# Reordering the per-engine work of one pipeline step in a fused xLSTM and mixture-of-experts block

**Profiler page.** How to read it: one execution, slowest core, us unless ns; L and a number is a source line. 1 busy time by engine, 2 the same in 40 slices (tenths; PEclk the granted TensorE clock), 3 DMA queues, 4 the chain that set the end, 5 groups by cost and what they waited for, 6 DMA issues and landing times. The chain is left out here.

```text
span 2058.7 us, 36471 instructions
## 1 busy us (share of the span) xinstructions
PE 1576.1 (77%) x10371; PEld 1267.1 (62%) x10371; DVE 1316.2 (64%) x4076; ACT 839.7 (41%) x2062; POOL 953.9 (46%) x945
## 2 busy tenths in 40 slices
PE   2698888888888888888888888888739998886000
PEld 1476677776677676677676777676627776665000
DVE  4477777777777777877778777777653333444222
ACT  1544554444554444554444455444215554443000
POOL 1224444455544455554455554445350004777676
PEclk8799988999999889999899899899859999999555
DMA  3432222322222322222322222222133435665333
GB/s 93 151 114 93 83 93 93 114 93 91 88 97 83 113 93 98 91 97 84 123 82 99 90 89 93 103 103 91 37 92 131 134 132 173 204 206 175 98 105 89
DMA packets 128042, 221.95 MB, mean 108 GB/s; under 512 B 20895, under 2 KB 84677, under 8 KB 123845
## 3 DMA queue, kind: packets, MB, share of 16 engines
q1 hardware_dynamic: 85509, 123.93, 17.4%
q0 software_dynamic: 30912, 76.07, 12.9%
q10 hardware_dynamic: 11520, 20.98, 2.7%
HBM read 160.29 MB, written 60.61 MB: 107 GB/s over the span
## 5 line engine op out<-in xcount | busy, mean ns | idle before, releaser
L1586 POOL TENSOR_SCALAR_AFFINE_SELECT decay<-decay 128x2048 f32<-128x2048 f32 x64 | 126.9, 2002 | 559.1 <-DMA decay<-stab_dram 559.1
L1641 POOL DMA_INDIRECT expert_rows<-slot_out,slot_idx x256 | 246.0, 961 | 276.9 <-issue 275.1
L725 PE MATMUL bank<-v,decay 128*128 128x132 f32 x2048 | 326.4, 311 | 1.1 <-DVE decay L987 0.5
L1425 ACT ACTIVATE decay<-decay,cols 128x128 f32<-128x128 f32 x1024 | 310.9, 387 | 0.0
L1598 POOL DMA_INDIRECT slot_in<-xn,slot_i x256 | 256.8, 1003 | 107.6 <-issue 77.0
L725 PEld LDWEIGHTS bank<-v,decay 128*128 128x128 f32 x2048 | 298.7, 221 | 5.4 <-DVE decay L987 2.7
L987 DVE TENSOR_TENSOR decay<-bank,decay 128x512 f32<-128x512 f32 x256 | 166.0, 685 | 38.5 <-PE bank L696 27.2
L671 PE MATMUL bank<-wvg,xm 128*128 128x272 f32 x512 | 135.9, 411 | 59.7 <-ACT xm L1399 59.7
L696 PE MATMUL bank<-qT,kT 32*128 32x128 f32 x2048 | 150.9, 305 | 39.7 <-DVE decay L987 38.0
L861 PE MATMUL bank<-tile_xT,w_now 128*128 128x512 f32 x320 | 158.7, 620 | 27.3 <-DVE tile_xT L1277 26.2
L1561 POOL DMA_INDIRECT x_rows<-table_x,x_idx x132 | 149.3, 1131 | 57.5 <-issue 55.9
(11 more groups left out here) (186 smaller groups left out, 2910.3 us busy)
## 6 DMA issues: line engine op xcount, KB each, us to landing
decay<-stab_dram SPq DMA_DIRECT2D x32, 2048.0 KB, 7.1
tile_rows<-slot_in SPq DMA_DIRECT2D x80, 256.0 KB
slot_out<-tile_out ACTq DMA_DIRECT2D x80, 256.0 KB, 2.0
h<-h_sb SPq DMA_DIRECT2D x32, 256.0 KB, 2.7
h_again<-h SPq DMA_DIRECT2D x32, 256.0 KB
out<-out_rows SPq DMA_DIRECT2D x32, 256.0 KB, 2.8
slot_in<-xn,slot_i POOLq DMA_INDIRECT x256, 2.2
expert_rows<-slot_out,slot_idx POOLq DMA_INDIRECT x256
```

The source lines that it names most:

```text
L725: last = T.matmul(o[:, k * HPK * E1:(k + 1) * HPK * E1], decay[st.g][:, b * NH + k * HPK + r, 0:L], v1[st.g][:, b, k, r, :, :].rearrange(" ...
L1425: last = A.activation(e, e, ACT.Exp, bias=cols[st.g][:, 0, b * NH + h:b * NH + h + 1])
L1586: Q.affine_select(out=m, in_=m, compare_op=ALU.is_ge, fill=MASKED, base=0, pattern=[[0, GH // 2], [1, L]], channel_multiplier=-1).then_inc ...
L1641: Q.indirect_dma_start(out=expert_rows[st.g][:, j, :], out_offset=None, in_=slot_out[0:rows, :], in_offset=bass.IndirectOffsetOnAxis(ap=sl ...
```

**Timings so far.**

| what | value |
|---|---|
| median of 3 timed executions | 2059.13 us (2048.16 to 2062.03) |
| the profiled execution: its time / its span | 2060.5 us / 2058.7 us |
| PE busy (PEld, the weight load) | 1576.1 us, 77% (1267.1 us, 62%) |
| DVE busy | 1316.2 us, 64% |
| POOL busy | 953.9 us, 46% |
| ACT busy | 839.7 us, 41% |
| mean granted clock of PE | 0.873 |
| mixer stage, 200 to 1400 us: PE / DVE / ACT / POOL busy | 1026.93 / 921.56 / 561.37 / 584.09 us of 1200 |
| the transposes of `xn` (L758) of two neighbouring steps start at | 718.81 and 763.36 us |

**Computes.**

```python
h = pe[x]                                       # (8, 2048, 128)
u = layernorm(h) @ W_up.T; x_m, x_og = split(u)  # 256 + 256
x_m = silu(causal_conv4(x_m) + conv_b)
q, k, v = x_m @ Wq.T, x_m @ Wk.T, x_m @ Wv.T     # 8 heads of 32
vecI, vecF = log(sigmoid(gates) + 1e-6)          # input and forget gate
# chunkwise mLSTM: inside a chunk scores * exp(logD - m), between chunks a decayed state
Dmat = exp(logD - m_comb)
num = (q * w) @ C + ((q @ k.T) * Dmat) @ v
h_m = num / (max(abs(den), exp(-m_comb)) + eps)
h = h + ((h_m + skip * x_m) * silu(x_og)) @ W_down.T
t = layernorm(h)
probs = softmax(t @ Wr.T + br); top2 = top_k(probs, 2)
h = h + sum over the two experts e of prob_e * (gelu(t @ W1[e] + b1[e]) @ W2[e] + b2[e])
```

**Patch.** No operation is added, removed or resized; the order of the slots changes, and the semaphore waits that go with it.

- POOL: `scale_rows` (the inverse root of the variance) and the eight scatters come before the gather of `po_rows`.
- DVE: `normalise_rows` moves from behind `sum_heads(st, 0)` to behind `weigh_k`; `decay_state` from behind `choose` to behind `gate_rows`; `sigmoid_gates` from behind head 1 to behind head 3; `keep_factors` from ahead of `sum_heads(st, 3)` to behind `sum_heads(st, 0)`; `keep_logits` and `find_top` stand together behind `sum_heads(st, 2)`.
- ACT: two heads' exponentials of the next step stand at the slot's end; before, one head's stood between the copies of k and the silu of its own step. The other cuts move by one head (3 to 4, 5 to 6).
- PE: `turn_factors` moves from behind `attend(st, 2)` to behind `attend(st, 0)`, `turn_xn` from behind `attend(st, 0)` to behind `attend(st, 1)`, `route` from behind `attend(st, 1)` to behind `attend(st, 2)`.

```diff
@@ -450,9 +450,9 @@
             pair(Step(NT // 2 - 2, 0), Step(NT // 2 - 2, 1), Step(FIRST - 1, 0))
             pair(Step(NT // 2 - 1, 0), LAST_TILE, Step(FIRST - 1, 1))
 
-        EARLY = 1
-        MID = 3
-        LATE = 5
+        EARLY = 2
+        MID = 4
+        LATE = 6
 
         def is_last(st):
             return st is LAST
@@ -625,6 +625,8 @@
                         wait(pe_, state_kept, G, st.prev, G)
                     else:
                         wait(pe_, cols_kept, 1, st, 1)
+                        if st.prev.exists and st.prev.prev.exists:
+                            wait(pe_, xn_T_kept, 1, st.prev.prev.prev, 1)
                     for k in range(KT):
                         last = T.matmul(SC[at + m][:, :], w[:, k, m * P:(m + 1) * P], xm[st.g][:, k, :], start=k == 0, stop=k == KT - 1)
                     last.then_inc(qk_proj, 1)
@@ -711,8 +713,6 @@
                 wait_apart(pe_, (ident_ready, 1), (row_factors, 4 * st.n + 4))
                 if st.prev.exists:
                     wait(pe_, sd_ready, NH, st.prev, NH)
-                    if st.prev.prev.exists:
-                        wait(pe_, xn_T_kept, 1, st.prev.prev.prev, 1)
                 for j in range(5):
                     last = T.transpose(SC[3][:, j * GH:(j + 1) * GH], row_f[:, j, :], ident[0:GH, 0:GH])
                 last.then_inc(cols_T, 1)
@@ -751,9 +751,11 @@
                     wait(pe_, sd_ready, NH, st, NH)
                 own(1).then_inc(heads_out, 1)
 
-            def turn_xn(st):
+            def turn_xn(st, factors=None):
 
                 wait(pe_, xn_ready, 1, st, 1)
+                if factors is not None:
+                    wait(pe_, cols_kept, 1, factors, 1)
                 for b in range(G):
                     last = T.transpose(SC[3][:, b * L:(b + 1) * L], xn[st.g][:, b, :], ident[:, :])
                 last.then_inc(xn_T, 1)
@@ -800,14 +802,14 @@
                 if not is_last(st):
                     turn_gates(nx)
                 attend(st, 0)
-                if pp.exists:
-                    turn_xn(pp)
+                if not is_last(st):
+                    turn_factors(nx)
                 attend(st, 1)
                 if pp.exists:
+                    turn_xn(pp, None if is_last(st) else nx)
+                attend(st, 2)
+                if pp.exists:
                     route(pp)
-                attend(st, 2)
-                if not is_last(st):
-                    turn_factors(nx)
                 attend(st, 3)
 
             pe_.wait_ge(zeroed, 2)
@@ -1137,40 +1139,38 @@
                 if pv.exists:
                     gate_output(pv)
                 weigh_k(st)
+                if pp.exists:
+                    normalise_rows(pp)
                 if not is_last(st):
                     bias_gates(nx, (0, 1))
                 if ppp.exists:
                     choose(ppp)
-                decay_state(st)
                 if pv.exists:
                     add_residual(pv)
                 if not is_last(st):
                     bias_gates(nx, (2, 3))
-                weigh_scores(st, range(0, 2))
+                weigh_scores(st, range(0, 4))
                 if not is_last(st):
                     sigmoid_gates(nx)
-                weigh_scores(st, range(2, 4))
                 if ppp.exists:
                     place_rows(ppp)
                 weigh_scores(st, range(4, 8))
                 if not is_last(st):
                     gate_rows(nx)
+                decay_state(st)
                 sum_heads(st, 0)
-                if pp.exists:
-                    normalise_rows(pp)
+                if not is_last(st):
+                    keep_factors(nx)
                 if ppp.exists:
                     place_tokens(ppp)
                     probabilities(ppp)
                 sum_heads(st, 1)
                 if pv.exists:
                     row_moments(pv)
+                sum_heads(st, 2)
                 if pp.exists:
                     keep_logits(pp)
-                sum_heads(st, 2)
-                if pp.exists:
                     find_top(pp)
-                if not is_last(st):
-                    keep_factors(nx)
                 sum_heads(st, 3)
                 normalise(st)
 
@@ -1451,16 +1451,13 @@
                     begin_conv(nx)
                 keep_q(st)
                 keep_k(st)
-                started = st.n if isinstance(st.n, int) else 1
-                if started:
-                    exp_weights(st, range(0, EARLY))
                 if not is_last(st):
                     A.preload_act_table_set("silu_and_others")
                     silu_x(nx)
                     A.preload_act_table_set("natural_log_exp_and_others")
                 if not is_last(st):
                     keep_v(nx, (0, 1))
-                exp_weights(st, range(EARLY if started else 0, MID))
+                exp_weights(st, range(EARLY, MID))
                 if not is_last(st):
                     keep_v(nx, (2, 3))
                     exp_gates(nx)
@@ -1470,10 +1467,12 @@
                 if ppp.exists:
                     exp_top(ppp)
                 exp_weights(st, range(LATE, NH))
+                if not is_last(st):
+                    exp_rows(nx)
                 if pp.exists:
                     keep_xn(pp)
                 if not is_last(st):
-                    exp_rows(nx)
+                    exp_weights(nx, range(0, EARLY))
 
             first = Step(0, 0)
             begin_conv(first)
@@ -1483,6 +1482,7 @@
             exp_gates(first)
             log_gates(first)
             exp_rows(first)
+            exp_weights(first, range(0, EARLY))
             steps(slot, act)
             exp_top(LAST.prev.prev)
             for st in (LAST.prev, LAST):
@@ -1601,12 +1601,12 @@
             def slot(st):
                 pp = st.prev.prev if st.prev.exists else st.prev
                 ppp = pp.prev if pp.exists else pp
+                if pp.exists:
+                    scale_rows(pp)
+                if ppp.exists and ppp.prev.exists:
+                    scatter_rows(ppp.prev)
                 cut_po_idx(st)
                 gather_po(st)
-                if ppp.exists and ppp.prev.exists:
-                    scatter_rows(ppp.prev)
-                if pp.exists:
-                    scale_rows(pp)
                 if not is_last(st):
                     cut_x_idx(st.after)
                     gather_x(st.after)
```

**After the run.** The edit saved 4.6% of the run time.

The changed kernel takes 1960.61 us (median of 4 executions, 1956.41 to 1963.81), against 2056.53 us for the kernel before in its 4 (2048.16 to 2062.03). The ratio is 0.9536, with a 95% interval of 0.9496 to 0.9576: 96 us, or 4.6%, faster. The profiled execution took 1963.81 us with a span of 1962.1 us.

What follows compares the result with a forecast made beforehand. PE was taken to set each 44.5 us mixer step. Savings of 4.3 us a step, less 0.5 and 0.5 given back and capped near 3.3, left about 3, over some 31 steps 92 us: 1967 us, range 1930 to 2030.

Steps and rivals of the forecast that it cites:

- The wait at the transposes of the normalised rows, 2.8 us a step: PE's wait before transposing `xn`, 2.8 us a step, would go, the rows being ready some 27 us early.
- The normalisation fits into DVE's wait at v's gates: On DVE, the 1.11 us of normalising would fall into its wait at v's gates, 2.0 us a step.
- 0.7 us a step from the earlier silu: Of PE's 1.7 us a step waiting for the silu, 0.7 would go; the skip term still holds it.
- 0.8 us a step from four heads weighed without the sigmoid between: Of PE's 1.1 us a step waiting at the second scores, 0.8 would go.
- 0.5 us a step given back at the row factors: PE would wait briefly for the row factors behind the first attention, losing 0.5 us a step.
- 0.5 us a step given back to the clock: Part of the attention would run in the stretch with the clock near half, losing 0.5 us a step.
- The mask holds back the convolution, which caps the gain near 3.3 us a step: ACT, after POOL's mask and two heads, would begin the convolution at about 729.3, capping the gain near 3.3 us.
- the sum of 3 us a step (1967 us): Net gain over the mixer steps: about 3 us a step, over some 31 steps 92 us, giving 1967 us.

**Why the prediction came out right, and where its steps did not.**

The main cause of the 96 us is that PE no longer stands still between its first and second attention, waiting for DVE to normalise the rows. With the early normalisation alone (and the order on POOL that it needs) the kernel takes 1954.75 us, 102 us less than before; with the rest of the change added, 1960.61 us. Moving PE's transposes behind the second attention, with the normalisation where it was and POOL's order as before, takes the same wait away and gives 79 us (1983.39 for 2062.82 us). The gain has two parts. In the 32 steps of the kernel with the early normalisation alone PE is idle 71.5 us less (122.6 for 194.1) and busy 31.3 us less (1149.6 for 1180.9), for the same matmuls at a higher granted clock (0.93 for 0.91). In the changed kernel the parts are 43.9 us idle (150.2 left) and 57.2 us busy (1123.7 left), at 0.96.

Point by point:

- **The wait at the transposes of the normalised rows, 2.8 us a step.** Right. It was 76.1 us in 27 steps and is gone, and each of the two ways to remove it, tried alone, brings most or all of the gain (1954.75 and 1983.39 us); the changed kernel does both. The normalised rows are ready 20 us before PE wants them, where 27 had been foreseen.
- **The normalisation fits into DVE's wait at v's gates.** Right. That wait fell from 54.8 to 20.8 us in 27 steps, and is 58.7 us again when the normalisation is put back. With the normalisation back in DVE's full stretch, PE's transposes left late, the changed kernel takes 1980.46 us, so its new place is worth 20 us on top. It depends on POOL's order: with that undone the kernel takes 2080.17 us, and DVE waits 4.2 us a step for the scatters that read the same buffer. The prediction did not price this condition.
- **0.7 us a step from the earlier silu.** Too large. PE's wait for it went from 47.0 to 37.7 us in 27 steps, 0.3 us a step. The silu must still wait for the skip term, which DVE computes behind the convolution: ACT's wait for it rose from 1.9 to 22.9 us.
- **0.8 us a step from four heads weighed without the sigmoid between.** This step failed, and its sign is wrong. The wait named did shrink, from 31.0 to 8.7 us in 27 steps, just that 0.8. But the sigmoid feeds the logarithm on ACT, with exponentials queued behind it, and in the end the row factors: ACT's wait before the logarithm rose from 1.0 to 38.2 us. With the sigmoid put back and all else as changed the kernel takes 1944.08 us, 16.5 us less: the move costs 0.5 us a step net.
- **0.5 us a step given back at the row factors.** Too small: 39.9 / 26 = 1.5 us. With the sigmoid early this wait was 3.2 us in all, so most of it belongs to the step above. PE's new 15.0 us inside the first attention had not been foreseen.
- **0.5 us a step given back to the clock.** Wrong sign, and the largest miss. I took the half-rate stretch as given and let more of the attention fall into it. In fact the wait itself was followed by a second half-rate stretch: before, the clock stood at the upper level, 2.4 GHz, during the 2.6 us wait and at 1.2 GHz from about 719 to 722 us, behind it (slices of 2 us of the trace show 1.00, then 0.70 and 0.50). That came behind 24 of 25 such waits between 200 and 1300 us; with the wait removed, by either way, it came behind none. For the same matmuls PE is busy 57.2 us less in the changed kernel, 1.8 us a step gained where 0.5 had been given back. The Trainium skill, "TensorE: Matmul & The Clock Gate", section "What's actually happening", puts it as "the default state is throttled, and activity releases the throttle"; this wait agrees, a pause of PE being what stands ahead of the drop, but other drops come with hardly a pause ahead of them (last section).
- **The mask holds back the convolution, which caps the gain near 3.3 us a step.** The wait is right in kind, the cap is not there. ACT's start of the convolution comes 2.2 us after PE's first transposes for it (0.7 before), since it waits for two heads' exponentials and these for the mask. It costs little: DVE waits for it 17.2 us in 27 steps, and the step between 200 and 1300 us became 3.7 us shorter. The working does not give 3.3 either: a start at 729.3 for 731.31 would have capped the gain at 2.0 us, and 3.3 is only 4.3 less the 1.0 given back.

So that the sum of 3 us a step (1967 us) met 96 / 31 = 3.1 is luck in part. The prediction took 3.8 us a step of PE's waits away (4.3 less 0.5) and gave 0.5 to the clock. Measured over the 32 steps, PE's idle time fell by 43.9 / 32 = 1.4 us a step and its busy time by 57.2 / 32 = 1.8: the silu's gain was half absent, the sigmoid's a loss, the new wait at the row factors underpriced, and a gain of the clock that was booked as a loss made up for them. The first steps hide a further miss: the attention of the third step starts 12 us later than before (188.00 for 176.14 us), so the later steps gained more than 3.1 us each.

Of the change as a whole, the early normalisation with POOL's order does the work. The ACT part (two heads' exponentials a step ahead) is worth 49 us inside the changed kernel (2009.29 us without it). There DVE's wait for exponentials grows from 21.2 to 47.2 us when it is undone, with the sigmoid late, and PE is busy 31 us more. What it is worth alone on the kernel before was not run, nor were PE's earlier row factors, nor POOL's order by itself; these stay open.

**What to carry to other kernels.**

Find the one place where the busiest engine stands still in every step, and try that part of a reordering alone before the rest is stacked on it: here the removal of one wait gave by itself as much as the whole change (1954.75 and 1960.61 us), and a companion move that shortened a visible wait lost more at two waits behind it. Before an operation is moved ahead, ask who still reads its output buffer; with POOL's old order, in which the scatters of that buffer end later, the whole change gained nothing. And look at the granted clock behind a pause of the tensor engine before pricing it: here 71.5 us of idle time removed took another 31.3 us of busy time with it. Not every pause costs that, as the next section shows.

**What the runs showed of the hardware.**

A pause of PE can cost more than its length. The 2.6 us before the transposes of the normalised rows were followed by a stretch at 1.2 GHz in 24 of 25 steps, and the drop came late in the pause or just behind it, so that the work behind it ran at half speed. In the step of the changed kernel below the clock is up during the first of its two new pauses, before the second half of the first attention (1.04 us, ending at 719.44 us), and falls in the second, before the transposes of the row factors (1.64 us, ending at 722.25 us):

```profile
core 0: us, PE busy (x) PEld busy (x) DVE busy (x) ACT busy (x) POOL busy (x), PEclk, DMA share, GB/s
...
719.00:721.00 2.00, 1.17 (x8) 0.97 (x8) 1.97 (x7) 0.03 (x1) 0.00 (x0) 1.00 0.00 0
721.00:723.00 2.00, 0.75 (x6) 0.71 (x6) 1.97 (x4) 1.15 (x4) 0.00 (x0) 0.58 0.05 12
723.00:725.00 2.00, 2.00 (x9) 2.00 (x10) 1.83 (x11) 0.00 (x0) 0.00 (x0) 0.50 0.52 131
```

But such a pause is neither enough nor needed. That second pause comes in 26 steps between 200 and 1300 us, and the clock falls in it or in the 2 us behind it in 7. Of the 21 drops there, 12 come during the second half of the scores or within 1 us behind it, with no pause of PE over 0.7 us in the 9 us ahead, as in this step, where that half runs from 470.26 to 472.92 us:

```profile
468.00:470.00 2.00, 1.94 (x36) 1.71 (x32) 1.26 (x3) 1.76 (x7) 1.39 (x3) 1.00 0.67 193
470.00:472.00 2.00, 1.71 (x24) 1.52 (x26) 1.97 (x5) 0.98 (x4) 1.67 (x2) 1.00 0.45 131
472.00:474.00 2.00, 2.00 (x18) 1.71 (x15) 1.70 (x6) 1.57 (x7) 0.00 (x0) 0.54 0.23 70
```

What in these steps decides when the clock falls stays open.

A DVE instruction of 0.17 us can last ten times as long beside POOL's mask. In the timeline of the changed kernel the mask (POOL L1586) is two instructions of 2.0 us each, so the first ends at 773.6 us, and so does the little addition on DVE (`ln_var`, 771.87 + 1.73):

```profile
771.57 3.97 POOL L1586 TENSOR_SCALAR_AFFINE_SELECT decay<-decay 128x2048 f32<-128x2048 f32 x2 [14.09 <-DMA decay<-stab_dram]
771.87 1.73 DVE L1063 TENSOR_SCALAR ln_var<-ln_mv 128x4 f32<-128x4 f32 x1
```

Before, the 27 such additions took 30.0 us and the 27 small subtractions of `below_top` 4.7; after, 10.2 (26 of them) and 25.7. The sum is nearly the same: who runs beside the mask changed, the cost did not. The Trainium skill, "SBUF — State Buffer", section "Who interferes with whom", says that DVE and GpSimd share a port pair, that a DVE instruction in a two-port mode, which a `tensor_scalar` can enter, contends for it for a whole instruction, and that one with two SBUF inputs contends with a GpSimd instruction that reads SBUF. The trace agrees as far as it goes: the addition is a `tensor_scalar` (its mode is not shown) and the subtraction has two SBUF inputs, and both were held up, while four `bn_stats`, which have one SBUF input, took 0.87 us both beside the mask (before, at 725.22 us) and ahead of it (after, at 729.83 us).
